# Pairwise decay of a state-space layer: differences of running sums by broadcast and two engines in place of a matmul

## What was changed

The running sums are stored once to memory, and for each unit a DMA spreads the eight heads' 128 sums to all 128 partitions (`load_cum`, in place of `load_seg`). A fourth table in `tm` holds the sums with tokens on partitions, made in the prologue by two more groups of transposes. ScalarE makes relu(sums[s] - sums[l]) for heads 0 to 3 (one activation per head, the bias from `tm`), VectorE min(sums[l] - sums[s], 0) for heads 4 to 7. The exponential reads these from SBUF and writes the PSUM tile that it wrote before; `masked` is a plain product. The segment matmuls, the clamp and the preparation of their operands on GpSimd are gone.

```diff
-        seg_d = nc.dram_tensor("seg_d", [H, 3, L], BF16).ap()
+        cum_d = nc.dram_tensor("cum_d", [C, H, P], F32).ap()
...
-            def load_seg(g, u):
-
-                ge(sp, s_seg, (unit(g, u) - 1).times(2))
-                src = seg_d[bass.ds(g * 2 * HH + (u // C) * HH, HH), :, (u % C) * P:(u % C + 1) * P]
-                sp.dma_start(seg_r[0:3, u % 2], src.rearrange("h k l -> k h l")).then_inc(s_segr[u % 2], 16)
-                sp.dma_start(seg_l[3:SEGK, u % 2], src.rearrange("h k l -> (h k) l")).then_inc(s_segr[u % 2], 16)
+            def load_cum(g, u):
+
+                ge(sp, s_exp, (unit(g, u) - 1).times(2))
+                n = fixed((g * 2 + u // C) * HH)
+                src = cum_d[u % C:u % C + 1, bass.ds(n, HH)].rearrange("a h l -> a (h l)")
+                sp.dma_start(cum[:, u % 2].rearrange("p h l -> p (h l)"), src.to_broadcast([P, HH * P])
+                             ).then_inc(s_cumld[u % 2], 16)
...
+                    load_gate(g, u)
                     if not (is_last(g) and u + 2 >= UNITS):
-                        load_seg(g, u + 2) if u + 2 < UNITS else load_seg(g + 1, u + 2 - UNITS)
-                    load_gate(g, u)
+                        load_cum(g, u + 2) if u + 2 < UNITS else load_cum(g + 1, u + 2 - UNITS)
...
-            pool.wait_ge(s_cum, 1)
-            for k in range(3):
-                rest = tmp[:, 1] if k == 0 else rest_of
-                pool.tensor_copy(parts[:, k], rest).then_inc(s_part, 1)
...
+            def fall(g, u):
+
+                g, u = (g + 1, 0) if u == UNITS else (g, u)
+                c, hb = u % C, u // C
+                ge(act, s_cumld[u % 2], At(g, 128, 16 * (u // 2 + 1)))
+                if c == 0:
+                    ge(act, s_hg[hb], At(g, 16, 16))
+                for h in range(HH // 2):
+                    ins = act.activation(cum[:, u % 2, h], cum[:, u % 2, h], ACT.Relu,
+                                         bias=tm[:, hb, 3, c, h:h + 1], scale=-1.0)
+                    if h % 4 == 3:
+                        ins.then_inc(s_fall, 1)
+
             def seg_exp(g, u):
                 g, u = (g + 1, 0) if u == UNITS else (g, u)
                 U = unit(g, u)
-                for b in range(2):
-                    ge(act, s_clamp, U + 1)
-                    act.activation(p_seg[:, b], p_seg[:, b], ACT.Exp).then_inc(s_exp, 1)
+                for b, made_by, sign in ((0, s_fall, -1.0), (1, s_fallv, 1.0)):
+                    ge(act, made_by, U + 1)
+                    ge(act, s_m, U.times(2) + b - 1)
+                    act.activation(p_seg[:, b], cum[:, u % 2, 4 * b:4 * b + 4].rearrange("p h l -> p (h l)"), ACT.Exp,
+                                   scale=sign).then_inc(s_exp, 1)
...
                     for t in early_split(g, u):
                         split_hi(t)
+                    if more:
+                        fall(g, u + 1)
                     if now:
                         from_psum(now[0], 0)
...
-                    dve.scalar_tensor_tensor(out=m_t[:, b * 4:b * 4 + 4],
-                                             in0=p_seg[:, b].rearrange("p (h l) -> p h l", h=4), scalar=1.0,
-                                             in1=g_cur[:, u % C][:, None, :].to_broadcast([P, 4, P]),
-                                             op0=ALU.min, op1=ALU.mult).then_inc(s_m, 1)
-
-            def clamp(g, u):
+                    dve.tensor_tensor(m_t[:, b * 4:b * 4 + 4], p_seg[:, b].rearrange("p (h l) -> p h l", h=4),
+                                      g_cur[:, u % C][:, None, :].to_broadcast([P, 4, P]), ALU.mult).then_inc(s_m, 1)
+
+            def fall(g, u):
 
                 g, u = (g + 1, 0) if u == UNITS else (g, u)
-                ge(dve, s_seg, unit(g, u).times(2) + 2)
-                v = p_seg[:].rearrange("p b (h l t) -> p (b h) l t", h=4, t=2)[:, :, :, 0]
-                dve.tensor_scalar(v, v, 0.0, None, ALU.min).then_inc(s_clamp, 1)
+                c, hb = u % C, u // C
+                ge(dve, s_cumld[u % 2], At(g, 128, 16 * (u // 2 + 1)))
+                if c == 0:
+                    ge(dve, s_hg[hb], At(g, 16, 16))
+                for h in range(HH // 2, HH):
+                    ins = dve.tensor_scalar(cum[:, u % 2, h], cum[:, u % 2, h], tm[:, hb, 3, c, h:h + 1], 0.0,
+                                            ALU.subtract, ALU.min)
+                ins.then_inc(s_fallv, 1)
...
                     if not (is_last(g) and u == UNITS - 1):
+                        fall(g, u + 1)
                         decayed_c(g, u + 1)
-                        clamp(g, u + 1)
...
-                pe.matmul(p_seg[:, b], seg_l[:, u % 2],
-                          seg_r[:, u % 2, 4 * b:4 * b + 4].rearrange("p h l -> p (h l)"),
-                          start=True, stop=True).then_inc(s_seg, 1)
...
                     if now:
                         project(now[0], 0)
-                    if more:
-                        segment(g, u + 1, 0)
-                    if now:
                         project(now[0], 1)
-                    if more:
-                        segment(g, u + 1, 1)
                     chunk(g, u)
```

More of the change, by code:

```diff
@@ L41 @@
 UNITS = 2 * C
-SEGK = 3 + 3 * HH
-BIG = 30000.0
-TMW = 3 * C * HH
+TMW = 4 * C * HH
 PLAN = [[("x", 0)], [("g", 0)], [("x", 1)], [("g", 1)], [("x", 2)], [("g", 2)], [("x", 3)], [("g", 3)],
@@ L143, in build @@
         acc = sb("acc", [P, C, DIM])
-        tm = sb("tm", [P, 2, 3, C, HH])
+        tm = sb("tm", [P, 2, 4, C, HH])
         d_par = sb("d_par", [P, 2, TH])
@@ L157, in build @@
         eb = sb("eb", [P, 2, HH, P])
-        seg_r = sb("seg_r", [P, 2, HH, P], BF16)
-        seg_l = sb("seg_l", [P, 2, P], BF16)
+        cum = sb("cum", [P, 2, HH, P])
         m_t = sb("m_t", [P, HH, P])
@@ L202, in build @@
         s_sgld = [sem("s_sgld0"), sem("s_sgld1")]
-        s_segr = [sem("s_segr0"), sem("s_segr1")]
+        s_cumld = [sem("s_cumld0"), sem("s_cumld1")]
         s_hg = [sem("s_hg0"), sem("s_hg1")]
@@ L207, in build @@
         s_wolo = sem("s_wolo")
-        s_seg = sem("s_seg")
         s_exp = sem("s_exp")
+        s_fall = sem("s_fall")
+        s_fallv = sem("s_fallv")
         s_m = sem("s_m")
@@ L218, in build @@
         s_cd = sem("s_cd")
-        s_clamp = sem("s_clamp")
         s_sdec = sem("s_sdec")
@@ L255, in build @@
         s_mv0 = sem("s_mv0")
-        s_part = sem("s_part")
         s_diag = sem("s_diag")
@@ L269, in build @@
         s_lgst = sem("s_lgst")
-        s_segst = sem("s_segst")
+        s_cumst = sem("s_cumst")
         s_tmst = sem("s_tmst")
         s_dve = sem("s_dve")
-        s_pool = sem("s_pool")
         s_fwld = sem("s_fwld")
@@ L361, in build @@
         tmp = x_tm[:, 0].rearrange("p c n -> p (c n)").rearrange("p (a b) -> p a b", a=4)
-        staging = x_tm[:, 1].rearrange("p c n -> p (c n)")[:, 0:NHG * TMW].rearrange("p (g q c h) -> p g q c h", g=NHG, q=3, c=C)
+        staging = x_tm[:, 1].rearrange("p c n -> p (c n)")[:, 0:NHG * TMW].rearrange("p (g q c h) -> p g q c h", g=NHG, q=4, c=C)
         mf = eb[:].rearrange("p b h l -> p b (h l)")
-        parts = eb[:].rearrange("p b h l -> p (b h l)").bitcast(BF16)[:, 0:3 * L].rearrange("p (k l) -> p k l", k=3)
-        rest_of = c_nx[:].rearrange("p c l -> p (c l)")
         w_hi1 = w_hi[:, 1].rearrange("p k n -> p (k n)")[:, 0:KD * NLR]
@@ L436, in load_half_group @@
                 U = unit(g, (hg - 1) * C)
-                all_ge((s_xdt, U))
+                all_ge((s_xdt, U), (s_exp, U.times(2)))
                 sp.dma_start(tm[:, hg].rearrange("p q c h -> p (q c h)"),
@@ L522, in _ @@
             sp.dma_start(lg_d, lgT).then_inc(s_lgst, 16)
-            sp.wait_ge(s_part, 3)
-            sp.dma_start(seg_d.rearrange("h k l -> h k l"), parts).then_inc(s_segst, 16)
+            sp.wait_ge(s_cum, 1)
+            sp.dma_start(cum_d.rearrange("c h l -> h c l"), tmp[:, 1].rearrange("p (c l) -> p c l", c=C)
+                         ).then_inc(s_cumst, 16)
             sp.wait_ge(s_e, 1)
@@ L527, in _ @@
                          ).then_inc(s_est, 16)
-            sp.wait_ge(s_tmv, 6)
+            sp.wait_ge(s_tmv, 8)
             sp.dma_start(tm_d.rearrange("g p n -> p g n"), staging.rearrange("p g q c h -> p g (q c h)")
                          ).then_inc(s_tmst, 16)
[L531 to L534, removed]
+            sp.wait_ge(s_cumst, 16)
+            load_cum(0, 0)
+            load_cum(0, 1)
             sp.wait_ge(s_tmst, 16)
@@ L651, in _ @@
             pool.memset(mask[:], 1.0).then_inc(s_set, 1)
-            pool.memset(seg_r[:], -1.0).then_inc(s_set, 1)
-            pool.memset(seg_l[:], 1.0).then_inc(s_set, 1)
             pool.memset(ones, 1.0).then_inc(s_set, 1)
-            pool.wait_ge(s_set, 5)
-            pool.memset(lgT[NE * NR:NE * NR + 1, :], 1.0).then_inc(s_set, 1)
-            pool.wait_ge(s_set, 6)
+            pool.memset(lgT[:], 1.0).then_inc(s_set, 1)
+            pool.wait_ge(s_set, 4)
```

(36 more changed lines are left out.)

## The program it belongs to

```python
dt = softplus(dt + dt_bias); A = -exp(A_log)
Ac = (A * dt) in chunks of 128 tokens            # (head, chunk, token)
A_cumsum = cumsum(Ac, axis=-1)
Lmat = exp(segment_sum(Ac))                      # exp(A_cumsum[l] - A_cumsum[s]) for s <= l, else 0
Gm = einsum('bclhn,bcshn->bclsh', Cch, Bch)
M = Gm * Lmat
Y_diag = einsum('bclsh,bcshp->bclhp', M, xch)
...                                              # states between chunks, Y_off
y = Y_diag + Y_off + D * x
y = rmsnorm(y) * norm_w * silu(gate)
s = y @ out_proj_w.T
out = x + s * silu(ffn(layernorm(x)))
```

## Where the time went without the edit

| | before |
|---|---|
| median of 3 runs | 1858.0 us (1855.14 to 1858.49) |
| profiled execution, its own time | 1858.68 us |
| span of the profile | 1856.9 us |
| TensorE matmul busy | 1740.6 us (94%) |
| VectorE busy | 1419.7 us (76%) |
| ScalarE busy | 1168.6 us (63%) |
| GpSimd busy | 1244.1 us (67%) |
| mean granted TensorE clock | 0.986 |
| DMA queue 1 | 262.28 MB, 45.6% of 16 engines' span |

### Profiler output for the unedited kernel

How to read it: one execution, slowest core, us unless ns; L and a number is a source line. 1 busy time by engine, 2 the same in 40 slices (tenths; PEclk the granted TensorE clock), 3 DMA queues, 4 the chain that set the end, 5 groups by cost and what they waited for, 6 DMA issues and landing times. The chain is left out here.

```text
span 1856.9 us, 29042 instructions
## 1 busy us (share of the span) xinstructions
PE 1740.6 (94%) x10246; PEld 1317.2 (71%) x10372; DVE 1419.7 (76%) x1590; ACT 1168.6 (63%) x1528; POOL 1244.1 (67%) x1238
## 2 busy tenths in 40 slices
PE   6789999999999999999999998999999999999895
PEld 4567767777677777777677776777677776777674
DVE  7769786887769887787859878697877878697654
ACT  4357666667557666666657666676666676676542
POOL 5327666687658766586666876587756877588563
PEclk9899999999999999999999999999999999999898
DMA  3335434554446444454444544454444543455331
GB/s 116 108 109 179 134 133 134 145 174 149 138 121 185 141 149 145 130 174 147 131 143 142 177 130 131 139 175 142 156 139 132 179 144 129 137 184 171 116 115 68
DMA packets 214867, 264.14 MB, mean 142 GB/s; under 512 B 17377, under 2 KB 153697, under 8 KB 214724
## 3 DMA queue, kind: packets, MB, share of 16 engines
q1 hardware_dynamic: 214724, 262.28, 45.6%
HBM read 190.01 MB, written 72.22 MB: 141 GB/s over the span
## 5 line engine op out<-in xcount | busy, mean ns | idle before, releaser
L1222 PE MATMUL pa<-xn_hi,w_hi 128*128 128x512 f32 x1160 | 491.1, 423 | 29.2 <-DVE m_t L987 16.8
L1222 PE MATMUL pa<-xn_hi,w_lo 128*128 128x512 f32 x1160 | 460.0, 397 | 0.0
L1222 PE MATMUL pa<-xn_lo,w_hi 128*128 128x512 f32 x1160 | 459.9, 396 | 0.0
L958 DVE SCALAR_TENSOR_TENSOR cv<-raw,w_par,cv 128x1023 f32<-128x1023 f32 (+2 forms) x240 | 380.3, 1585 | 67.0 <-ACT cv L767 58.3
L600 POOL TENSOR_TENSOR w_lo<-w_raw,w_hi 128x512 fp32r<-128x512 f32 x144 | 201.3, 1398 | 229.7 <-issue 117.3
L647 POOL TENSOR_TENSOR yg_lo<-yg,yg_hi 128x512 fp32r<-128x512 f32 x128 | 192.3, 1502 | 206.2 <-ACT yg_hi L798 206.2
L1222 PEld LDWEIGHTS pa<-xn_hi,w_hi 128*128 128x128 f32 x1160 | 220.7, 190 | 61.6 <-issue 15.8
L1222 PEld LDWEIGHTS pa<-xn_hi,w_lo 128*128 128x128 f32 x1160 | 218.9, 189 | 52.6
L1222 PEld LDWEIGHTS pa<-xn_lo,w_hi 128*128 128x128 f32 x1160 | 219.8, 189 | 46.6 <-issue 0.2
L752 ACT ACTIVATE raw<-pa 128x512 f32<-128x512 f32 x160 | 92.8, 592 | 213.7 <-PE pa L1222 213.7
L777 ACT ACTIVATE xT<-cv 128x1024 f32<-128x1024 f32 x72 | 76.3, 1059 | 224.1 <-DVE cv L958 220.6
(11 more groups left out here) (201 smaller groups left out, 3277.7 us busy)
## 6 DMA issues: line engine op xcount, KB each, us to landing
sgx_in<-sgx_d SPq DMA_DIRECT2D x128, 512.0 KB, 3.7
eb<-e_d SPq DMA_DIRECT2D x112, 512.0 KB, 4.3
w_raw<-w_in SPq DMA_DIRECT2D x145, 260.0 KB, 4.0
sgx_d<-sg_out SPq DMA_DIRECT2D x68, 512.0 KB, 5.6
sgx_d<-cv SPq DMA_DIRECT2D x60, 512.0 KB, 3.5
wo_raw<-w_out SPq DMA_DIRECT2D x16, 1032.0 KB, 6.2
acc<-hidden SPq DMA_DIRECT2D x4, 512.0 KB, 5.0
seg_r<-seg_d SPq DMA_DIRECT2D x128, 6.0 KB
```

Of the source, the lines that this page charges most:

```text
L958: dve.scalar_tensor_tensor(out=cv[:, j:L], in0=raw[:, 0:L - j], scalar=w_par[:, t.slot, 3 - j:4 - j], in1=cv[:, j:L], op0=ALU.mult, op1=AL ...
L1222: ins = pe.matmul(out, a, b, start=first and i == 0, stop=last and i == n - 1)
```

## On the chip

New time over old: 1.011, so slower.

The change made the kernel slower: 1877.6 us median of 6 runs (1869.15 to 1886.06) against 1856.7 us, a ratio of 1.011 with a 95% interval of 1.0075 to 1.0146. The forecast was 1789 us, between 1772 and 1815.

What follows compares the result with a forecast made beforehand. The prediction took TensorE to bound the kernel where the change acts. Removed matmuls and wait summed to about 78 us off, 1780 us; with 10 us given back it predicted 1789 us, between 1772 and 1815.

Steps and rivals of the forecast that it cites:

- The removed matmuls: On TensorE, two segment matmuls per unit go, 256 in all, at 0.23 to 0.25 us each: 59 to 64 us off.
- The removed wait, 16.8 us: TensorE's wait before the segment matmul for the masked product goes, 16.8 us in all; that product is needed a projection later.
- Its idle time holds: ScalarE's four added 128-wide activations per unit, 0.15 to 0.25 us each, up to 128 us in all, fit its idle time.
- VectorE's trade: On VectorE, one 693 ns clamp is exchanged for four ops on as many columns, estimated at 0.8 to 1.2 us.
- Loaded a unit ahead, so hidden: The DMA's 128 added broadcasts of 512 KB are loaded a unit ahead, so their 4.3 us landing is hidden.
- The way to be slower that was named: Broadcasts delay the unit's other loads, eb's included, by 0.8 us per unit, 100 us in all: 1880 us; slower given 0.06.
- I give back 10 us: A faster TensorE meets the convolution's chain on ScalarE and VectorE more often; 10 us of the saving is returned.

## Looking back

### Why the forecast was wrong

The main cause: in the changed kernel TensorE no longer sets the length of a unit, and what was added on ScalarE, VectorE and the DMA does. With 240 matmuls (56 us by their starts) put back into TensorE's queue without a wait the kernel took 1879.5 us against 1877.6, no difference that can be measured. With three quarters of ScalarE's and VectorE's new instructions and nearly all of the new DMA traffic taken away at once it took 1804.0 us: those three cost 74 us together, more than the 54 us (by the ratio) that are then gained over the kernel before. Cut alone (by ratios to the kernel before), ScalarE's part gave 31 us (1843.7), VectorE's 19 (1858.6) and the DMA's 17 (1859.7).

- **The removed matmuls: the size was nearly right.** They were put at 59 to 64 us. With the added work cut, TensorE's busy time was 55 us under that of the kernel before.
- **The removed wait, 16.8 us: not gained.** The wait did go, but with the added work cut TensorE was still idle for 113.6 us (116.3 before). Time saved at one wait came back at others, for VectorE's and ScalarE's products.
- **"Its idle time holds" ScalarE's four activations per unit: the step that failed first.** Its 170 idle us in 500 were taken as room. But the four activations stand in order ahead of the reading of the projection, the first tap of the convolution and the exponential, and VectorE's masked product and its taps wait for these. With three of the four away the kernel was 31 us faster, and VectorE's wait for the exponential went from 80.4 to 46.7 us. The size was off as well: 388 ns for an activation of 128 columns, estimated at 150 to 250. The kernel before had the hint, since an activation of 1024 columns took 1059 ns without and 1243 ns with a scale and a bias read per partition. On this the Trainium skill, page "ScalarE: Activation LUTs", section "What ACT_TABLE_LOAD costs", gives 280 ns plus 0.833 ns per column with such a bias, an estimate of 387 ns by that page for 128 columns; the trace agrees.
- **VectorE's trade was mis-sized and taken as free.** The four instructions that replace the clamp were put at 0.8 to 1.2 us per unit; they kept VectorE busy for 1.99 us, and three of them cost 19 us. The shortest and the median duration are near the estimate, the mean of 558 ns is not (minimum, median, maximum in ns):

```profile
L981 DVE TENSOR_SCALAR cum<-cum,tm x512: 270/279/1392, 123.4 to 1828.7; 128x128 f32<-128x128 f32 x171
```

  Two places in the changed kernel's timeline, the first with GpSimd idle from 1130.18 to 1130.96 us, the second with GpSimd at work when the first and the last of the four start:

```profile
1128.16 2.02 POOL L636 TENSOR_TENSOR st_dec<-st,tm 128x512 f32<-128x512 f32 x1
...
1129.80 1.05 DVE L981 TENSOR_SCALAR cum<-cum,tm 128x128 f32<-128x128 f32 x4
...
1130.96 2.15 POOL L594 TENSOR_TENSOR w_lo<-w_raw,w_hi 128x512 fp32r<-128x512 f32 x1 [0.79 <-ACT w_hi L708]
```

```profile
1142.20 1.28 POOL L594 TENSOR_TENSOR w_lo<-w_raw,w_hi 128x512 fp32r<-128x512 f32 x1 [6.30 <-issue]
...
1142.59 2.59 DVE L981 TENSOR_SCALAR cum<-cum,tm 128x128 f32<-128x128 f32 x4
...
1143.78 1.32 POOL L641 TENSOR_TENSOR yg_lo<-yg,yg_hi 128x512 fp32r<-128x512 f32 x1
```

  The group of four takes 1.05 us in one and 2.59 us in the other. The same holds all through the trace. Of the 512 instructions, 228 start while GpSimd is inside a TENSOR_TENSOR (an instruction with two tensor inputs): each of them took over 400 ns, 905 ns on average, and ended 78 to 88 ns after that GpSimd instruction. Of the other 284, all but one took 285 ns or less, those that start during a GpSimd copy too. So these VectorE instructions were held until GpSimd's was done: an estimate from these numbers is 228 times 630 ns, 144 of the 286 us of summed durations of the 512. What the holding costs the kernel was not tried apart. The old clamp, whose operand lay in PSUM, took 682 to 700 ns each time, with GpSimd at work or not. The Trainium skill, page "GPSIMD Engine Reference", section "1. Specifications", says that GpSimd shares its SBUF interfaces with VectorE, with contention for VectorE instructions in a two-port mode or with two SBUF inputs; the trace agrees that there is contention, and no run here shows in which mode these instructions ran.
- **"Loaded a unit ahead, so hidden" was true of the sums and missed the rest.** No engine waits for the sums that are spread to all partitions. But the traffic lengthened some stores of the convolution's buffer on which ScalarE depends: its wait rose from 10.5 to 31.5 us, and went to 13.5 us with the spread cut to one partition, which gave 17 us. The way to be slower that was named, other transfers such as eb's delayed by 0.8 us per unit on the path, was right in kind, at a sixth of the 100 us: eb's landing did grow by 0.9 us, but VectorE's wait for it fell from 11.4 to 1.3 us. That its 1880 us lies next to the measured 1877.6 is luck.
- **"I give back 10 us" for TensorE meeting the other chains** was the term that stood for all of this. It was 55 us of removed work given back whole, and 21 us on top. Part is the clock: the same 10124 matmuls kept TensorE busy for 1714.8 us in the changed kernel (mean granted clock 0.973) and for 1685.6 us with the added work cut (0.984). The clock is not the main part: with both engines' cuts 30 of 540 stretches of 3 us lay under 0.95, more than the 24 of the changed kernel, and the kernel was 49 us faster (1828.8 us).

What stays open: how ScalarE's 31 us divide between the place of its activations in the order and their length, since no run moved them; and how much of VectorE's 19 us is GpSimd's holding.

### What to carry to other kernels

Work taken from an engine that is 94% busy gains time only until the next chain through the other engines sets the unit; in this kernel that chain became longer by the change itself. So follow the in-order chain of each other engine through one unit, with the new instructions at their place in the queue, instead of adding their durations to an idle share. A quick test of where the bound lies is to put the removed work back without its waits; if the time stays, the removal as such was worth nothing there. Splitting one wide instruction into one per head multiplies the fixed cost: on ScalarE 128 columns took 388 ns where 512 took 595 ns. And a VectorE instruction on SBUF may have to be timed with its neighbour: here its duration depended on what GpSimd was doing when it started.

### What was not expected of the hardware

- 56 us more of matmuls cost no measurable time, because they took the place of idle time and the granted clock was higher (a median of 0.982 over six executions, against 0.975). In the profiled executions 6 instead of 24 of 540 stretches of 3 us lay under 0.95. The Trainium skill, page "TensorE: Matmul & The Clock Gate", section "What's actually happening", calls 1.2 GHz the clock after idle and 2.4 GHz that after busy time; the trace agrees, with granted means of 0.64 and 0.79 where TensorE had been idle for 2.9 us.
- A VectorE instruction on 128 columns in SBUF took between 270 and 1392 ns in one kernel, a factor of five, with the same shape and operands. The 228 of 512 that started inside a GpSimd TENSOR_TENSOR all ended 78 to 88 ns after it; GpSimd copies held none.
